# A spectral mixing layer on eight cores: ScalarE writes x plus the row constants ahead of the inverse, and VectorE adds the two PSUM halves in two operations

**Trace summary.** How to read it: one execution, slowest core, us unless ns; L and a number is a source line. 1 busy time by engine, 2 the same in 40 slices (tenths; PEclk the granted TensorE clock), 3 DMA queues, 4 the chain that set the end, 5 groups by cost and what they waited for, 6 DMA issues and landing times.

```text
span 460.0 us, 11540 instructions; the slowest of 8 cores (455.1 to 460.0 us)
## 1 busy us (share of the span) xinstructions
PE 433.7 (94%) x4816; PEld 363.0 (79%) x4816; DVE 304.1 (66%) x589; ACT 163.6 (36%) x272; POOL 132.3 (29%) x101
## 2 busy tenths in 40 slices
PE   2898999999999998999787999999999999999997
PEld 2887889789887887878555788888888888888885
DVE  0354656568555784666996787777777777777762
ACT  1455464656447363573513121212121211212110
POOL 0001505021130632302311443434343434343430
PEclk9999999999999999999999899999999999999999
DMA  7998377987548877489425599988777778882213
GB/s 201 317 323 291 139 237 213 355 231 270 177 161 311 278 228 219 171 313 301 130 92 171 173 309 305 301 275 236 227 234 231 231 237 252 274 246 122 91 58 125
DMA packets 49862, 104.13 MB, mean 226 GB/s; under 512 B 3092, under 2 KB 36116, under 8 KB 41876
## 3 DMA queue, kind: packets, MB, share of 16 engines
q1 hardware_dynamic: 49812, 103.40, 69.8%
HBM read 69.83 MB, written 33.55 MB: 225 GB/s over the span
## 4 chain that ended last, share of the span: by engine, by line
PE 85%; DMA 6%; DVE 6%; issue 2%; ACT 0%; SPq 0%; DVEq 0%
PE ps L430 12%; PE ps L409 12%; PE ps L407 12%; PE ps L408 12%; PE ps L467 7%; PE ps L460 6%; PE ps L401 6%; PE ps L478 5%; DMA xbuf<-xw 5%; PE ps L443 3%; PE ps L441 3%; PE ps L442 3%; PE ps L451 3%; DVE q L645 1%; DVE modes L635 1%
## 5 line engine op out<-in xcount | busy, mean ns | idle before, releaser
L407 PE MATMUL ps<-u_hi,fuse_hi 128*128 128x512 f32 x256 | 102.1, 399 | 0.6 <-DVE ot_even L676 0.6
L409 PE MATMUL ps<-u_hi,fuse_lo 128*128 128x512 f32 x256 | 101.9, 398 | 0.0
L408 PE MATMUL ps<-u_lo,fuse_hi 128*128 128x512 f32 x256 | 101.7, 397 | 0.0
L700 POOL TENSOR_TENSOR q<-q,q_cut 128x704 f32<-128x704 f32 x21 | 37.7, 1796 | 149.8 <-DVE q_cut L648 149.8
L629 DVE TENSOR_TENSOR Y_lo<-ps,Y_hi 128x528 fp32r<-128x528 f32 x64 | 45.1, 707 | 50.9 <-ACT Y_hi L534 50.2
L430 PE MATMUL ps<-cst,xbuf 128*64 128x66 f32 x2048 | 67.2, 226 | 9.2 <-DMA xbuf<-xw 8.5
L430 PEld LDWEIGHTS ps<-cst,xbuf 128*64 128x64 f32 x2048 | 64.1, 140 | 13.5 <-issue 12.9
L720 POOL TENSOR_TENSOR u_lo<-u_odd,u_hi 128x512 fp32r<-128x512 f32 x32 | 41.2, 1287 | 78.5 <-ACT u_hi L523 78.5
L720 POOL TENSOR_TENSOR u_lo<-fuse_raw,u_hi 128x512 fp32r<-128x512 f32 x32 | 41.2, 1288 | 63.8 <-ACT u_hi L523 63.8
L409 PEld LDWEIGHTS ps<-u_hi,fuse_lo 128*128 128x128 f32 x256 | 48.4, 189 | 11.7
L534 ACT ACTIVATE Y_hi<-ps 128x528 fp32r<-128x528 f32 x64 | 39.1, 612 | 50.7 <-PE ps L430 50.7
(11 more groups left out here) (42 smaller groups left out, 566.0 us busy)
## 6 DMA issues: line engine op xcount, KB each, us to landing
xbuf<-xw SPq DMA_DIRECT2D x31, 1024.0 KB, 8.1
et<-spill SPq DMA_DIRECT2D x64, 256.0 KB, 4.6
xbuf<-xp SPq DMA_DIRECT2D x16, 1024.0 KB, 8.9
out<-ot_even SPq DMA_DIRECT2D x8, 1024.0 KB, 6.3
spill<-E_hi SPq DMA_DIRECT2D x14, 512.0 KB, 4.3
spill<-E_lo SPq DMA_DIRECT2D x14, 512.0 KB, 4.4
out<-ot_odd SPq DMA_DIRECT2D x7, 1024.0 KB, 6.4
xbuf<-xw SPq DMA_DIRECT2D x2, 512.0 KB, 7.5
```

What stands on the lines that cost most here:

```text
L407: mm(mix_out(o), w_hi, u_hi[m % 2][:, k, :], start=(k == 0), stop=False)
L408: mm(mix_out(o), w_hi, u_lo[m % 2][:, k, :], start=False, stop=False)
L409: return mm(mix_out(o), w_lo, u_hi[m % 2][:, k, :], start=False, stop=(k == CB - 1))
```

**Starting point.**

- median of 3 runs: 462.46 us (461.7 to 462.75)
- the profiled execution: time / span: 461.79 us / 460.0 us
- TensorE (PE) matmuls busy: 433.7 us, 94%
- VectorE (DVE) busy: 304.1 us, 66%
- ScalarE (ACT) busy: 163.6 us, 36%
- GpSimd (POOL) busy: 132.3 us, 29%
- chain that ended last: PE 85%, DMA 6%, DVE 6%, issue 2%

**Task.**

```python
Z = jnp.fft.rfft2(x, axes=(-2, -1), norm='ortho')
hr, hi = _complex_linear(Zr, Zi, w1_real, w1_imag, b1_real, b1_imag)
hr = jax.nn.gelu(hr, approximate=False)
hi = jax.nn.gelu(hi, approximate=False)
yr, yi = _complex_linear(hr, hi, w2_real, w2_imag, b2_real, b2_imag)
yr = _softshrink(yr, LAM)
yi = _softshrink(yi, LAM)
Zr_out = jnp.where(mask, yr, Zr)      # mask: the lowest 64 x 33 modes
Zi_out = jnp.where(mask, yi, Zi)
y = jnp.fft.irfft2(Zr_out + 1j * Zi_out, s=(h, w), axes=(-2, -1), norm='ortho')
y = jnp.einsum('oc,bchw->bohw', fuse_w, y)
return x + y
```

**Patch.** Ahead of a piece's inverse, ScalarE writes x plus the row constant into the buffer of u, one row of the tile at a time (four operations of 128x128, with the constant as the bias). VectorE then adds PSUM half 0 and PSUM half 1, each in one operation of 128x512, in place of four operations of 128x128 and one of 128x512. For the first eight pieces the places of the new ScalarE steps are given by hand; for the others they stand two pieces ahead of the copy to u_hi.

```diff
+PREFILL = 2
+PREFILL_BEHIND = {("i0", 0, FIRST - 1): [0], ("s2", 3, LAST): [1, 2], ("l2", 1, LAST): [3], ("i1", 0, FIRST): [4],
+                  ("i0", 0, FIRST): [5], ("i2", 3, FIRST): [6], ("i2", 4, FIRST): [7]}
+ACT_STEPS = [step for job in with_later("i2", "u", lambda job: 0 if job[1] >= FIRST else 2)
+             for step in [job] + [("x", n, FIRST) for n in PREFILL_BEHIND.get(job, [])]]
...
+            def prefill(m, k):
+                s = TURN[m, k]
+                if s == 0:
+                    act.wait_ge(fuse_lo_ready, CB)
+                if k == 0:
+                    tile_in(act, m)
+                if (m, k) == (1, 0):
+                    act.wait_ge(job_done, DONE["l1", L_JOBS - 1, LAST])
+                if (m, k) in ((0, 0), (0, FIRST)):
+                    act.wait_ge(evac["e0_act"], CB if k else FIRST)
+                if m >= 2:
+                    act.wait_ge(uhi_ready, TURN[m - 2, k] + 1)
+                    act.wait_ge(ulo_ready, TURN[m - 2, k] + 1)
+                rows = u[m % 2][:, k, :].rearrange("p (h w) -> p h w", w=W)
+                x_in_tile = xt[:, m % XB, k, :].rearrange("p (h w) -> p h w", w=W)
+                for h in range(TH):
+                    at = m * TH + h
+                    last = copy(rows[:, h, :], x_in_tile[:, h, :], ACT.Identity, bias=e0[:, k, at:at + 1])
+                last.then_inc(ux_ready, 1)
...
-            for m, k in PIECES[len(AHEAD):]:
-                raise_u(m, k)
+            ahead = len(AHEAD)
+            for n in range(ahead, len(PIECES) + PREFILL):
+                if n < len(PIECES):
+                    prefill(*PIECES[n])
+                if n - PREFILL >= ahead:
+                    raise_u(*PIECES[n - PREFILL])
...
-                if s == 0:
-                    dve.wait_ge(fuse_lo_ready, CB)
-                if k == 0:
-                    tile_in(dve, m)
-                if (m, k) in ((0, 0), (0, FIRST)):
-                    dve.wait_ge(evac["e0_act"], CB if k else FIRST)
-                if m >= 2:
-                    dve.wait_ge(uhi_ready, TURN[m - 2, k] + 1)
-                    dve.wait_ge(ulo_ready, TURN[m - 2, k] + 1)
+                dve.wait_ge(ux_ready, s + 1)
                 rows = u[m % 2][:, k, :].rearrange("p (h w) -> p h w", w=W)
-                x_in_tile = xt[:, m % XB, k, :].rearrange("p (h w) -> p h w", w=W)
-                for h in range(TH):
-                    last = nc.vector.scalar_tensor_tensor(rows[:, h, :], i2_out(m, k)[:, h, 0, :], e0[:, k, m * TH + h:m * TH + h + 1],
-                                                          x_in_tile[:, h, :], ALU.add, ALU.add)
-                last.then_inc(ux_ready, 1)
-                dve.wait_ge(ux_ready, s + 1)
+                nc.vector.tensor_tensor(rows, i2_out(m, k)[:, :, 0, :], rows, ALU.add).then_inc(half_ready, 1)
+                dve.wait_ge(half_ready, s + 1)
                 nc.vector.tensor_tensor(rows, i2_out(m, k)[:, :, 1, :], rows, ALU.add).then_inc(u_ready, 1)
```

More of the change, by code:

```diff
@@ L128 @@
 DVE_STEPS = with_later("l2", "v", lambda job: 0 if job[2] == LAST else 3)
-ACT_STEPS = with_later("i2", "u", lambda job: 0 if job[1] >= FIRST else 2)
+PREFILL = 2
[3 more added lines that the diff above has]
+             for step in [job] + [("x", n, FIRST) for n in PREFILL_BEHIND.get(job, [])]]
 def spectral_mix(nc, xw, xp, mlp, b1, b2, fuse_t, const, out, spill):
@@ L248, in spectral_mix @@
         i2_done, mix_done = sem("i2_done"), sem("mix_done")
-        ux_ready, u_ready, uhi_ready, ulo_ready = sem("ux_ready"), evac["u_ready"], sem("uhi_ready"), sem("ulo_ready")
+        ux_ready, half_ready, u_ready, uhi_ready, ulo_ready = sem("ux_ready"), sem("half_ready"), evac["u_ready"], sem("uhi_ready"), sem("ulo_ready")
         out_ready = sem("out_ready")
@@ L527, in forward_job @@
                     raise_u(*PIECES[j])
+                    return
+                if stage == "x":
+                    prefill(*PIECES[j])
                     return
```

**Effect.** Change in run time: -0.54%.

The changed kernel took 460.05 us (median of 6 runs, 459.33 to 476.01) beside 462.42 for the kernel before in the same runs; the ratio is 0.9946 with a 95% interval of 0.9936 to 0.9957, a gain of 2.5 us (2.0 to 3.0). The forecast said 461.2.

A forecast was written before the change was run, and what follows sets the result against it. TensorE, without idle time from 263 us, was taken as the bound, so only the last forward jobs and hand-over could gain: 0.86 + 0.4, about 1.3 us, giving 461.2 us, range 460.0 to 462.4.

The forecast's parts named there:

- The final part, with 56 of the 64 pieces, gives nothing: From 263 us TensorE has no idle time, so shorter VectorE steps bring nothing for the 56 pieces formed there.
- 0.43 us a piece, and pieces one and two are in the chain, 0.86 us: First half 0.69 us, not 1.12; pieces one and two, in the chain of waits at 220 to 227 us, give 0.86.
- Piece three gives nothing: The third early piece ends on VectorE ahead of another wait, so its shorter forming gives nothing.
- 0.4 us at the first output addition: The last two early pieces precede the first output addition; 0.4 of TensorE's 0.6 us wait there was counted as gain.
- The sixth piece ends ahead of the return of et and gives nothing: The sixth early piece ends ahead of another wait, such as et's return from DRAM, and gives nothing.
- ScalarE's work costs nothing: Rows of 0.28 us, about 1.15 a piece, fit ScalarE's idle time; copies at 219.93 us slip some 0.15, harmlessly.
- that fear: ScalarE rows of 0.4 us or more delay the modes' copies over a microsecond: about 463.5 us; slower by over 0.2%: 0.07.

**Why the prediction was right in direction and too small.**

The main cause of the 2.5 us: VectorE's shorter forming of the early pieces, in the 45 us before the final part. Its four row operations of 1.12 us became one of 0.69, which shortens the chain of waits twice directly, and once more because GpSimd's step for the third piece then gets out of the way of VectorE's clipping step; TensorE's clock also falls less often. With only the first three pieces changed the mean core span fell by 1.93 us (0.6 to 0.7 of it from fewer falls of the clock), with only the last five early ones by 0.66, with only the 56 late ones by 0.03.

- **The final part, with 56 of the 64 pieces, gives nothing: right.** TensorE is busy 87.00 of 87 and 100.00 of 100 us there before and after, though VectorE's work there went from 65.42 to 52.76 us and from 71.68 to 58.38. With the late pieces alone changed the ratio was 1.0001 (0.9984 to 1.0019), and the stretch from the second tile's first mix to the end, 197.6 us, was no shorter.
- **0.43 us a piece, and pieces one and two are in the chain, 0.86 us: nearly right.** The four row operations, 1.12 us, became one of 0.68 to 0.69. The first piece gave 0.44, the second 0.34, since V ahead of it (VectorE's subtraction of the old modes, two inputs in SBUF) now runs into GpSimd's u_lo and takes 0.99 us in place of 0.89. With row operations kept and only x and the constant moved to ScalarE, four took 0.87 us.
- **Piece three gives nothing: this step failed.** It does end ahead of another wait: VectorE stood idle 0.20 us behind it, for TensorE's layer-2 matmuls, so its own 0.43 us is no gain. But GpSimd's u_lo of this piece (the rest that the rounded copy leaves) lies over VectorE's next clipping step, which took 1.27 us under it and takes 0.53 alone; u_lo came earlier against it and the step took 0.83. That is 0.44 us on seven of the eight profiled cores. With the third piece alone changed the clipping step took 0.83 us too, on the two of eight cores whose clock did not fall ahead of it. With GpSimd's step held back until the clipping was done, the clipping took 0.53 us, and V behind it 1.84 in place of 0.89: the two engines exclude each other in that pair of steps. The Trainium skill's page SBUF — State Buffer (section "SBUF: two separate sides") states such an exclusive lock for a GpSimd operation against a two-port or two-input one of VectorE; the traces agree.
- **0.4 us at the first output addition: mis-sized.** It gave 0.72 us on a core whose clock falls at 252 us, 9.13 to 8.41 us from the return of et (the inverse's input, which comes back from DRAM) to the first mix of the second tile. I had taken 0.4 of the 0.6 us that the page shows as idle. The two pieces ahead of it got 0.86 us shorter, so all of the wait went, and with it 0.1 to 0.2 us of overlap that a wait costs: without it a mix matmul starts before the inverse matmuls ahead of it have ended. Behind it another 0.1 us went, as the first mix matmul after the wait took 0.34 us to the next one and not 0.23; that is the 0.10 us by which everything behind it got shorter.
- **The sixth piece ends ahead of the return of et and gives nothing: failed on cores whose clock does not fall there.** VectorE forms it behind that return. On a core without the fall TensorE then waited for GpSimd's u_lo of this piece, 1.00 us with the old steps and 0.57 to 0.59 with the new, and the stretch went from 8.11 to 7.68 us. Where the clock falls this wait is not there, and the profile before, with a fall on all eight cores, doesn't show it.
- **Left out: the clock.** In the kernel before, 200 of 232 cores (eight in each of 29 runs) had their clock fall to 1.2 GHz at least once, and 51 twice; in the changed one 16 of 40, and one twice. The first fall came as TensorE returned from the wait of 1.88 us for piece two, and cost 0.82 us net on one core of the profile before; with the wait at 1.48 us it is in none of the eight profiled cores. Over all profiles it fell on 16 of 40 cores with the old wait and on none of 24 with a shorter one. Having no second fall (at 252 us, behind the wait for et) is worth 0.73 us with the new steps. In the profiled executions the falls avoided make about 0.3 of the 2.5 us (0.82 - 0.44 on one core of eight, 0.73 on three of eight). Why the second fall became rarer is not settled. The length of the wait for et does not decide it: in the changed kernel it was 1.88 to 2.05 us on the three cores without the fall and 1.83 to 2.40 on the five with it. With the first three pieces alone 39 of 72 cores had no fall at all, with the last five 10 of 80, and before 32 of 232.
- **ScalarE's work costs nothing: right, from a wrong price.** A row takes 0.388 us and not 0.28, close to the 0.4 at which the forecast feared a loss, but four overlap to 1.29 us, near the 1.15 forecast (four times 0.28 is 1.12). The two pieces took 2.44 us and not the 3.2 of that fear; the overlap was not foreseen, so this came out right in part by luck, and ScalarE's copies of the modes start at 219.88 us in place of 219.93, 0.11 us late against the rest of that core; TensorE's matmuls behind them wait for VectorE's copies. The Trainium skill's page ScalarE: Activation LUTs, section "What ACT_TABLE_LOAD costs", gives 280 ns plus 0.833 ns an element for an ACTIVATE with a pointer bias, 387 ns here as an estimate; the trace agrees with 388.

The measured sum over the eight profiled cores: 0.78 for the two pieces, 0.55 up to the end of the clipping step (0.44 on seven cores and the fall on one), 0.99 at the hand-over (0.72, and 0.27 from the falls), 0.10 behind it, and 0.12 in the stretch that ends with the return of et, where no cause was looked for and cores differ by more.

**What to carry to other kernels.**

A step that is off the chain on its own engine may still set when another engine's work runs, and that work may block a third step that is on the chain: look for an instruction that takes longer at one place than its group's median (here 1.27 us against 0.53) and ask what runs beside it. Moving the blocker is not enough, since it may land on the next step that it excludes: held back until the clipping was done, it made the subtraction behind it take 1.84 us in place of 0.89. In these traces a step with one input in PSUM kept its 0.89 us beside the same GpSimd step, so the place beside such a step is one to try; that was not done here. A shortened wait of TensorE ahead of dense work can also save a fall of its clock, a gain that comes on some cores and not on others. And where a clock can fall, the chain has two forms: a step with slack on a core whose clock fell can be what TensorE waits for on one whose clock did not, so look at a core of each kind.

**What the runs showed of the hardware that was not expected.**

- Four VectorE operations of 128x128 took 1.12 us with PSUM, a constant and x as operands, and 0.87 us with PSUM and one SBUF operand; one of 128x512 took 0.69.
- A TENSOR_SCALAR of 128x704 from SBUF to SBUF took 0.53 us alone and, in the kernel before, 1.23 to 1.52 where a GpSimd step of 1.27 us had begun 0.1 to 0.4 us before it; a TENSOR_TENSOR with both inputs in SBUF took 0.89 alone and 1.84.
- A fall of TensorE's clock cost 0.82 us at 226 us, and at 252 us 1.02 us with the old steps (9.13 against 8.11) and 0.73 with the new. Shortening one wait of TensorE (1.88 to 1.48 us in the changed kernel) went with no fall of the clock behind it on any of the 24 profiled cores with the first three pieces prepared by ScalarE; with the old wait it fell on 16 of 40.
